# The third layer's gathered rows in fp32 up to TensorE, in place of three bf16 parts

## What was changed

The rows stay fp32. TensorE transposes each column's 96 floats directly from the gathered tile into one of two banks, ScalarE copies 96 x 512 fp32 to SBUF once a step, and a column is two fp32 products with fp32 weights, one with 400 outputs and one with 384. The cuts into parts, their buffers and their semaphores go, and GpSimd takes a chunk's 56 rows in one go. The buffer of a chunk is refilled after its transposes, by the semaphore `transposed2`.

```diff
--- before.py
+++ after.py
@@ -170,7 +170,7 @@
         b32 = sb("b32", [P, F])
 
 
-        wz = [sb(f"wz{q}", [P, WN], BF16) for q in range(2)]
+        wz = sb("wz", [ZW, NA + NB])
         ident_b = sb("ident_b", [P, P], BF16)
         tz = sb("tz", [P, 2, 768])
         hid = sb("hid", [P, 2, 512])
@@ -179,13 +179,7 @@
 
         scales = qtemp[:, 0:4 * JC].rearrange("p (b a j) -> p b a j", b=2, a=2)
         peak = ea[:, 3:5, :].rearrange("p a j -> p (a j)")[:, 0:J + 1]
-        tz_b = tz[:, :, :].rearrange("p b w -> p (b w)").bitcast(BF16).rearrange(
-            "p (b j s e) -> p b j s e", b=2, j=G, s=3)
-
-        parts = ea[:, 4:6, :].rearrange("p a j -> p (a j)")[:, 0:2 * V * 192].bitcast(BF16).rearrange(
-            "p (b j k f) -> p b j k f", b=2, j=3 * V, k=4)
-        rest_f = sb("rest", [P, V * ZW])
-        rest = rest_f[:, :].rearrange("p (j f) -> p j f", f=32)
+        rest_f = sb("rest", [P, 2 * PICKS * NCH + 2])
         NQ = PICKS * NCH
         high_of, low_of = rest_f[:, 0:NQ + 2], rest_f[:, NQ + 2:2 * NQ + 2]
 
@@ -193,7 +187,6 @@
 
         staged = zout[:, :, :].rearrange("p b w -> p (b w)")
         w_f, w_sub = staged[:, 0:WN], staged[:, WN:WN + 2 * NB]
-        w_rest = staged[:, WN + 2 * NB:2 * WN + 2 * NB]
         w121 = staged[:, 2 * WN + 2 * NB:2 * WN + 2 * NB + 1]
 
         lowest = ea[:, 5]
@@ -240,8 +233,6 @@
         shown_p = [bank[q][:, 0:P] for q in range(2)]
         picked_p = [bank[4 + q] for q in range(2)]
 
-        turned01 = bank[0].bitcast(BF16).rearrange("p (j w) -> p j w", j=G)
-        turned2 = bank[1].bitcast(BF16)[:, 0:G * P].rearrange("p (j w) -> p j w", j=G)
         y = psum[:, 2 * 512:8 * 512].rearrange("p (j a w) -> p j a w", j=3, a=2)
         place = (0, 1, 0, 2)
 
@@ -287,13 +278,6 @@
                 return None
             return (i if b == 1 else i - 1, 1 - b, c - 1, s - lag + NG)
 
-        def next_split(b, c, s):
-
-            if isinstance(c, int) and (c == NCH or (c == NCH - 1 and s >= NG - 2)):
-                return None
-            v = s // 2 + 1
-            return (b, c, v) if v < NV else (1 - b, c + 1, 0)
-
         def chunks(eng, body):
 
             for b in range(2):
@@ -441,7 +425,7 @@
                     sp.wait_ge(sem("spread"), 16 * NT * 3)
                 sp.dma_start(dst_rows[:, :].rearrange("p (j w) -> p j w", w=F), spread_rows(b, c)
                              ).then_inc(sem("dst_rows_loaded"), 16)
-                hold(sp, sem("split2"), NV * (c - 1))
+                hold(sp, sem("transposed2"), NG * (c - 1))
                 load_idx(2, b, c)
                 sp.dma_start(zrow(b, ZW)[:, :, ZA:ZE],
                              d["a10"].rearrange("(p j) w -> p j w", j=J)[:, cols(c), :]
@@ -570,29 +554,9 @@
                     take(zrow(b, ZW)[:, j, ZS:ZS + F], table[2], idx[:, b, j:j + 1]
                          ).then_inc(sem(f"gathered2_{b}"), 16)
 
-            def split_rest(b, c, v):
-
-                hold(pool, sem("split2"), c * NV + v)
-                hold(pool, sem("split_high"), c * NV + v + 1)
-                pool.tensor_tensor(rest, zrow(b, ZW)[:, v * V:(v + 1) * V, :].rearrange(
-                    "p j (s f) -> p (j s) f", s=3), parts[:, (b + v) % 2, :, 0, :], ALU.subtract
-                    ).then_inc(sem("split_rest"), 1)
-
-            def split_low(b, c, v):
-
-                hold(pool, sem("split_mid"), c * NV + v + 1)
-                pool.tensor_tensor(parts[:, (b + v) % 2, :, 2, :], rest, parts[:, (b + v) % 2, :, 1, :],
-                                   ALU.subtract).then_inc(sem("split2"), 1)
-
-            def step2(i, b, c, s):
-                if s < -(-JC // TAKES) and not (isinstance(c, int) and c >= NCH - 1):
-                    take_rows(i if b == 0 else i + 1, 1 - b, c + 1, TAKES * s, TAKES * (s + 1))
-                if nxt := next_split(b, c, s):
-                    (split_rest if s % 2 == 0 else split_low)(*nxt)
-            take_rows(0, 0, 0, 0, JC)
-            split_rest(0, 0, 0)
-            split_low(0, 0, 0)
-            steps(pool, step2, 0)
+            def rows2(i, b, c):
+                take_rows(i, b, c, 0, JC)
+            chunks(pool, rows2)
             fix_and_fetch(2)
             for k in (3, 4):
                 gather(k, F, F)
@@ -699,21 +663,6 @@
             root(2)
 
 
-            def split_high(b, c, v):
-
-                if v == 0:
-                    act.wait_ge(sem("ready2"), c + 1)
-                after(act, sem("transposed2"), 2 * (c * NV + v) - 2)
-
-                z = zrow(b, ZW)[:, v * V:(v + 1) * V, :].rearrange("p j (s f) -> p (j s) f", s=3)
-                copy(parts[:, (b + v) % 2, :, 0:4:3, :],
-                     z.unsqueeze(2).broadcast_to([P, 3 * V, 2, 32])).then_inc(sem("split_high"), 1)
-
-            def split_mid(b, c, v):
-
-                act.wait_ge(sem("split_rest"), c * NV + v + 1)
-                copy(parts[:, (b + v) % 2, :, 1, :], rest).then_inc(sem("split_mid"), 1)
-
             def step2(i, b, c, s):
                 at = behind(i, b, c, s, 1)
                 if at:
@@ -723,15 +672,9 @@
                     n = c * NG + s
                     act.wait_ge(sem("transposed2"), n + 1)
                     after(act, sem("column2"), G * (n - 1))
-                    copy(tz_b[:, s % 2, :, 0:2, :].rearrange("p j s e -> p j (s e)"), turned01)
-                    copy(tz_b[:, s % 2, :, 2, :], turned2).then_inc(sem("transposed_copied2"), 1)
+                    copy(tz[0:ZW, s % 2, 0:512], bank[s % 2][0:ZW, :]).then_inc(sem("transposed_copied2"), 1)
                 if at:
                     relu2(at, 2)
-                nxt = next_split(b, c, s)
-                if nxt and s % 2 == 0:
-                    split_high(*nxt)
-                elif nxt:
-                    split_mid(*nxt)
                 if at:
                     relu2(at, 3)
                     _, _, cc, g = at
@@ -759,8 +702,6 @@
 
                 act.wait_ge(sem("summed2"), JC // 2 * (c + 1))
                 act.activation(eo[b][:, :, 0:16], eo[b][:, :, 0:16], ACT.Tanh).then_inc(sem("tanh2"), 1)
-            split_high(0, 0, 0)
-            split_mid(0, 0, 0)
             steps(act, step2, 1)
             tanh2(1, NCH - 1)
 
@@ -918,14 +859,12 @@
                     columns(at, 0)
                 if behind(i, b, c, s, 0):
                     n = c * NG + s
-                    if s % 2 == 0:
-                        pe.wait_ge(sem("split2"), c * NV + s // 2 + 1)
-                    after(pe, sem("transposed_copied2"), n)
+                    if s == 0:
+                        pe.wait_ge(sem("ready2"), c + 1)
+                    after(pe, sem("transposed_copied2"), n - 1)
                     for j in range(G):
-                        for q in range(3):
-                            to = turned01[:, j, q * P:(q + 1) * P] if q < 2 else turned2[:, j]
-                            ins = pe.transpose(to, parts[:, (b + s // 2) % 2, 3 * ((s % 2) * G + j) + q].rearrange(
-                                "p k f -> p (k f)"), ident_b[:, :])
+                        ins = pe.transpose(bank[s % 2][0:ZW, j * P:(j + 1) * P],
+                                           zrow(b, ZW)[:, s * G + j, :], ident[:, :])
                     ins.then_inc(sem("transposed2"), 1)
                 if at:
                     columns(at, 1)
@@ -942,17 +881,11 @@
                         after(pe, sem("act_product2"), m)
                     else:
                         after(pe, sem("product2"), 3 * m + (0, -1, 1)[j])
-                    rows_ = [tz_b[:, g % 2, j, q] for q in range(3)]
-                    for r in range(2):
-                        for q in range(2):
-                            ins = pe.matmul(y[:, place[j], 1, 0:NB], rows_[1 + r],
-                                            wz[q][:, NA + r * NB:NA + (r + 1) * NB],
-                                            start=(r == 0 and q == 0), stop=(r == 1 and q == 1))
-                    ins.then_inc(sem("hidden2"), 1)
-                    for q in range(2):
-                        ins = pe.matmul(y[:, place[j], 0, 0:NA], rows_[0], wz[q][:, 0:NA],
-                                        start=(q == 0), stop=(q == 1))
-                    ins.then_inc(sem("column2"), 1)
+                    turned = tz[0:ZW, g % 2, j * P:(j + 1) * P]
+                    pe.matmul(y[:, place[j], 1, 0:NB], turned, wz[:, NA:NA + NB], start=True, stop=True
+                              ).then_inc(sem("hidden2"), 1)
+                    pe.matmul(y[:, place[j], 0, 0:NA], turned, wz[:, 0:NA], start=True, stop=True
+                              ).then_inc(sem("column2"), 1)
             pe.wait_ge(sem("weights2_ready"), 1)
             steps(pe, step2, 1)
             turn_carry(2)
@@ -1116,12 +1049,10 @@
             for r in range(2):
                 v = w_f[:, NA + r * NB:NA + r * NB + 3 * P]
                 link(stt(v, v, ALPHA * PW_V / 3.0 ** 0.5, w_sub[:, r * NB:r * NB + 3 * P], ALU.mult, ALU.add))
```

(12 more changed lines are left out.)

## The computation

```python
def _forward(x, edge_src, edge_dst, edge_vec, emb, norm, W1, W2):
    xs = jnp.concatenate([x[edge_src, :8], x[edge_dst, :8]], axis=1)
    xv = jnp.concatenate([x[edge_src, 8:].reshape(E, 8, 3), x[edge_dst, 8:].reshape(E, 8, 3)], axis=1)
    y1, y2 = _sph(edge_vec)
    h = 2.0 ** 0.5 * jax.nn.relu(emb @ W1 / 10.0 ** 0.5)              # 16 hidden values per edge
    w = (h @ W2 / 16.0 ** 0.5).reshape(E, 7, MUL, MOUT)               # 7 x 16 x 8 weights per edge
    wa_s, wb_s, wa_g, wb_g, wc, wd, we = [w[:, i] for i in range(7)]
    s_out = PW_S * (einsum('eu,euw->ew', xs, wa_s) + INV_SQRT3 * einsum('eui,ei,euw->ew', xv, y1, wb_s))
    g_out = PW_S * (einsum('eu,euw->ew', xs, wa_g) + INV_SQRT3 * einsum('eui,ei,euw->ew', xv, y1, wb_g))
    v_out = PW_V * (INV_SQRT3 * einsum('eu,ek,euw->ewk', xs, y1, wc) + INV_SQRT3 * einsum('eui,euw->ewi', xv, wd)
                    + einsum('eui,ea,iak,euw->ewk', xv, y2, W3J121, we))
    s_act, gates = TANH_GAIN * tanh(s_out), TANH_GAIN * tanh(g_out)
    edge_ftr = concatenate([s_act, (gates[:, :, None] * v_out).reshape(E, 24)], axis=1) * norm[:, None]
    return segment_sum(edge_ftr, edge_dst, num_segments=N)
```

## The kernel as it stood

| | |
|---|---|
| time, median of 3 runs | 11380.73 us (11374.08 to 11383.29) |
| profiled execution | 11376.16 us, span 11374.2 us |
| mean granted TensorE clock | 0.86 |
| busy: PE, DVE, ACT, POOL | 74%, 66%, 31%, 71% |
| chain of waits: POOL, issue, DVE, PE, ACT | 45%, 21%, 16%, 12%, 5% |

### Its profile

The page is one execution under the profiler, slowest core; times in us unless marked ns, Lnnn a source line. Parts: engine busy times, 40 slices in busy tenths (PEclk is TensorE's granted clock), DMA queues, the critical chain, the costliest instruction groups (busy, mean ns, idle before and its releaser), DMA issues.

```text
span 11374.2 us, 144441 instructions
## 1 busy us (share of the span) xinstructions
PE 8394.7 (74%) x44782; PEld 4707.8 (41%) x44782; DVE 7519.7 (66%) x12934; ACT 3534.0 (31%) x11347; POOL 8100.6 (71%) x8042
## 2 busy tenths in 40 slices
PE   2279999719999922666666666662999996999993
PEld 2245555405555511333333333331555553555552
DVE  9622233137777743999999999995766662666663
ACT  0034333200000002777777777772000001100000
POOL 6777777577777767776767767665777775777776
PEclk9976566559999966999999999996999996999996
DMA  3145454211111111111111111101111110111111
GB/s 129 16 54 69 56 67 62 35 22 32 32 32 32 33 38 24 24 31 25 25 31 24 31 25 25 31 18 26 30 30 30 33 30 22 33 30 31 32 30 27
DMA packets 903857, 399.99 MB, mean 35 GB/s; under 512 B 749673, under 2 KB 874230, under 8 KB 903149
## 3 DMA queue, kind: packets, MB, share of 16 engines
q1 hardware_dynamic: 658730, 269.24, 10.9%
q0 software_dynamic: 244672, 125.53, 7.8%
HBM read 224.25 MB, written 169.99 MB: 35 GB/s over the span
## 4 chain that ended last, share of the span: by engine, by line
POOL 45%; issue 21%; DVE 16%; PE 12%; ACT 5%; DMA 1%; DVEq 1%; ACTq 0%; POOLq 0%; SPq 0%
POOL zin L482 25%; POOL ea L482 6%; PE psum L890 6%; ACT prod L745 4%; POOL fetched L482 4%; DVE prod L1496 3%; DVE att L1506 3%; DVE fetched L1506 3%; PE psum L948 3%; POOL spread L487 3%; POOL dst_rows L482 2%; POOL att L482 2%; POOL qtemp L482 2%; DVE zout L1162 2%; DVE zin L1187 1%
## 5 line engine op out<-in xcount | busy, mean ns | idle before, releaser
L482 POOL DMA_INDIRECT zin<-table,idx x5264 | 5151.4, 979 | 1645.6 <-issue 1524.3
L890 PE MATMUL psum<-zin,dst_rows 128*128 128x448 bf16 (+1 forms) x21168 | 4317.2, 360 | 244.5 <-DVE dst_rows L1282 243.7
L890 PEld LDWEIGHTS psum<-zin,dst_rows 128*128 128x128 bf16 x21168 | 2077.9, 98 | 2146.2 <-DVE dst_rows L1282 257.4
L948 PE MATMUL psum<-wz,tz 128*128 128x400 bf16 x6272 | 1474.9, 362 | 1135.2 <-DVE prod L1496 1132.9
L638 ACT ACTIVATE dst_rows<-ident,rest 128x128 f32<-128x128 f32 x1014 | 407.0, 402 | 4150.7 <-PE psum L881 4131.4
L948 PEld LDWEIGHTS psum<-wz,tz 128*128 128x128 bf16 x6272 | 595.1, 104 | 1754.2 <-DVE prod L1496 1264.3
L1293 DVE TENSOR_TENSOR hid<-psum,dst_rows 128x448 f32<-128x448 f32 (+1 forms) x1008 | 629.6, 625 | 1025.5 <-PE psum L890 1022.5
L745 ACT ACTIVATE prod<-psum,hid 128x48 f32<-128x48 f32 x6272 | 1257.2, 390 | 102.5 <-PE psum L953 82.4
L1496 DVE TENSOR_TENSOR prod<-psum,hid 128x768 f32<-128x768 f32 x1176 | 1081.6, 947 | 222.3 <-ACT hid L755 187.7
L1282 DVE TENSOR_TENSOR dst_rows<-psum,part_row 128x896 bf16<-128x896 f32 x1014 | 1095.2, 1080 | 1.6 <-PE psum L881 1.6
L605 ACT ACTIVATE tz<-psum 128x512 bf16<-128x512 bf16 (+4 forms) x1205 | 854.7, 755 | 742.3 <-PE psum L856 399.2
(11 more groups left out here) (268 smaller groups left out, 8044.0 us busy)
## 6 DMA issues: line engine op xcount, KB each, us to landing
rows<-zout SPq DMA_DIRECT2D x112, 896.0 KB
zin<-table,idx POOLq DMA_INDIRECT x5264
rows<-zout SPq DMA_DIRECT2D x28, 952.0 KB
spread<-ea SPq DMA_DIRECT2D x33, 784.0 KB
zin<-in_a SPq DMA_DIRECT2D x28, 896.0 KB
zin<-spread SPq DMA_DIRECT2D x28, 896.0 KB
dst_rows<-spread SPq DMA_DIRECT2D x28, 896.0 KB
ea<-table,src_idx POOLq DMA_INDIRECT x728
```

Of the source, the lines that this page charges most:

```text
L482: return pool.indirect_dma_start(out=dst, out_offset=None, in_=src, in_offset=bass.IndirectOffsetOnAxis(ap=index, axis=0))
L890: ins = pe.matmul(picked_p[odd][:, 0:n], hot_rows[odd][:, way, :], thirds(k)[third][:, way, :], start=(way == 0 and third == 0), stop=(way ...
L948: ins = pe.matmul(y[:, place[j], 1, 0:NB], rows_[1 + r], wz[q][:, NA + r * NB:NA + (r + 1) * NB], start=(r == 0 and q == 0), stop=(r == 1 ...
```

## A guess before measuring

VectorE was taken to set the third layer's pace at 8.47 us a step, TensorE 12.6 at half clock. A quarter of the time there gives 9.3, 0.85 more times 392, about 330 us: 11700 us, range 11330 to 12700.

## Timing with the edit

Change in run time: +0.9%.

| | before | after |
|---|---|---|
| time, median | 11382.01 us (11374.08 to 11389.59) | 11483.72 us (11478.44 to 11492.42) |
| ratio to before | | 1.009 (95% interval 1.0073 to 1.0108) |
| span of the profiled execution | 11374.2 us | 11480.8 us |
| mean granted clock, whole span | 0.86 | 0.87 |

The changed kernel is 102 us slower. The page of the kernel after: busy time, and three of its rows of 40 slices.

What follows compares the result with a forecast made beforehand.

Steps and rivals of the forecast that it cites:

- VectorE sets the pace, and the work taken from ScalarE and GpSimd is worth nothing: Third layer: VectorE busy 468.60 of 500 us; removed copies and subtractions lie off it, at most about 200 us back.
- A column takes 1.5 us at full clock and 2.9 at half: Third layer, TensorE: fp32 products of 400 and 384 outputs, scaled from 512-element products of 1.00 and 1.89 us.
- At full clock a step takes 8.6 us, for 8.47 before: Third layer: TensorE's 6.6 us fits under VectorE, but a column's way through ScalarE and VectorE makes the step 8.6 us.
- A quarter of the steps' time runs at half clock: Third layer: share expected between the first layer's fp32 work, granted 0.59, and the third layer's bf16 work, granted 0.92.
- The first layer's 0.59: Granted clock of the first layer's fp32 work, shown busy all 400 us; the new stream was expected between it and 0.92.
- A step at half clock takes 12.6 us: Third layer: four columns of 2.9 us and transposes of 1.0 us on TensorE, which then sets the step.
- the prediction's own formula: Mean step of the third layer: 1 / (0.75/8.6 + 0.25/12.6) = 9.3 us, 0.85 more than now.

## Afterwards

### Why the direction was right and the size was not

The prediction said slower, 11700 us in a range of 11330 to 12700; the kernel took 11483.72 us. It forecast 320 us more and 102 came.

**The main cause.** The change makes a column's products 1.32 us instead of 1.00 at full clock and 2.61 instead of 1.95 at half clock, while VectorE, which sets the pace, gains nothing. With everything else of the change in place and the products rounded to single bf16 passes, the kernel took 11185.18 us, 0.983 of before: without the longer product passes the change does not lose. More than half of the loss arises where long columns meet the half clock, after TensorE's waits for VectorE. With 260 small matmuls a chunk filling those waits, so that the granted clock went from 0.92 to 1.00 in the third layer, the changed kernel took 11351.98 us, 132 us less, 0.997 of before. The kernel before gained 0.55% from 72 such fillers a chunk, so the distance between the two fell from 0.90% to 0.29%: about two thirds of the loss come from the half clock by the times, and 2.2 of 4.0 us a chunk by the distances between VectorE's steps. The kernel before with fillers was granted 0.97 and not 1.00, but what it had left of the half clock lay almost all in steps that VectorE's own work fills; full clock could have given it some 0.2 us a chunk more.

**The rest.** Of the remaining 1.8 us a chunk, about 1.2 are at the end of every iteration of the hardware loop (the last two steps of a chunk, compared between chunks with and without such an end), where ScalarE starts 1.2 to 2.5 us late. About 0.6 are the net of the other steps: at full clock, steps in which VectorE has only products and sums take 7.37 us for 6.6 to 7.2, 1.7 us a chunk more, and steps in which VectorE has other work take 1.1 less. This split is arithmetic on traces; no run isolated it. The end of the loop costs the change 1.1 us a chunk without any fillers as well (1.3 for 0.2 before), and it is not an effect of long columns: with single bf16 passes it costs 1.3 too. With only TensorE's part changed and the cuts into parts kept as dead work it costs 0.35, so it goes with what the change took from ScalarE and GpSimd or with their new order. Which of these makes ScalarE start late is open.

**Step by step.**

- *VectorE sets the pace, and the work taken from ScalarE and GpSimd is worth nothing.* Right in the sum. With only TensorE's part of the change made and the cuts kept as dead work, the kernel took 11497.91 us, 1.0093 of before, like the change with its 1.009.
- *A column takes 1.5 us at full clock and 2.9 at half.* Too long: 1.32 and 2.61. The figure was scaled from a first-layer product measured start to start, 1.00 us for 512 elements. The third layer's products, one behind the other, take 4 cycles an output, 0.65 us for 384 at full clock; at that rate 512 would be 0.85 us, so about 0.15 us of the scaled figure was something between that product and the next group.
- *At full clock a step takes 8.6 us, for 8.47 before.* The difference of 0.13 came out, by luck, as it was taken without a sum; its base did not hold. With fillers a step takes 117.8 / 14 = 8.41 us after the change and 116.0 / 14 = 8.29 before it, 0.12 more. But the measured 8.47 already held the kernel's own time at half clock, about 2.5 us a chunk or 70 us in all, and the prediction added the half clock on top of it.
- *A quarter of the steps' time runs at half clock.* This step failed. The granted clock was 0.92 in the third layer before and after. A stretch that is full or half throughout with mean 0.92 is at half clock for 16% of the time, not 25%. The first layer's 0.59 was no guide to this stream, although TensorE was busy for 400 of 400 us there; why it was granted so little was not tested. In the kernel after the clock fell behind a wait of 4.44 us (to 6616.15), and was full again before 6624 us:

```profile
6612.00:6616.00 4.00, 0.00 (x0) 0.00 (x0) 3.93 (x4) 0.34 (x1) 0.00 (x0) 1.00 0.00 0
6616.00:6620.00 4.00, 3.85 (x6) 2.19 (x7) 3.45 (x4) 0.18 (x1) 0.00 (x0) 0.51 0.00 0
6620.00:6624.00 4.00, 4.00 (x9) 2.06 (x8) 1.79 (x2) 2.34 (x13) 0.00 (x0) 0.64 0.00 0
6624.00:6628.00 4.00, 3.25 (x14) 1.82 (x13) 2.80 (x3) 1.95 (x10) 0.00 (x0) 1.00 0.24 19
```

(Length, busy time of TensorE, weight loads, VectorE, ScalarE and GpSimd, then the clock.) The Trainium skill ("TensorE: Matmul & The Clock Gate", section "HAM oscillation — how this bites in real kernels") describes this pattern: a wait between bursts brings the half clock, and the next burst starts slowly. The trace agrees, with 0.51 for the first 4 us behind the wait.
- *A step at half clock takes 12.6 us.* This failed as well. Four columns of 2.61 us and the transposes of 1.0 are 11.4 us of TensorE at half clock. And a step that meets the half clock seldom runs at it throughout: the stretch behind the wait above ends within three columns, and the two places of the chunk where steps with only products and sums meet the half clock most took 8.7 and 9.7 us in the mean, 10.1 at most.

Put together, 16% in place of 25% in the prediction's own formula gives 1 / (0.84/8.6 + 0.16/12.6) = 9.06 us a step, 230 us more in 392 steps. With 8.41 in place of 8.6 it is 8.88 us, 160 us more. To reach the measured 8.75 (122.5 / 14), 0.28 more than before and 111 us in all, the step at half clock has to be about 11 us in place of 12.6. So the share of time at half clock was the largest error, about 110 us, then the step at full clock with about 70 and the step at half clock with about 50. That the direction came out right is the mechanism and not luck: TensorE's longer columns at half clock are more than half of the loss. What the prediction did not name at all is the end of the loop's iterations, 1.1 of the 4.0 us a chunk.

### What to carry to other kernels

When an engine off the bottleneck gets more work, ask which of its waits still hide it, at full and at half clock: the average busy share (65% before and 77% after here) said there was room, and most of the loss sat in five of 14 steps. Keep apart how often TensorE is at half clock and how long a step at half clock is, and read both from the stage's own trace and not from another stage. A measured base already holds the half clock that the kernel meets; add only what the change brings. Work in TensorE's idle time can pay: 72 useless matmuls a chunk made the kernel before 0.55% faster.

### What the runs showed that was not expected

- With products of single bf16 passes TensorE was busy for 950 of 2000 us and was granted 0.50 throughout, while VectorE was busy for 97%: the kernel that never left half clock in the third layer was the fastest, 11185.18 us.
- That kernel took 112.5 us a chunk, with VectorE busy for nearly all of it, and the kernel before 118.5; so about 6 us a chunk of the kernel before went to its six products a column and the cuts into parts together. No run takes the two apart.
- Computing the fourth column of a step before the third lowered the granted clock of the layer from 0.92 to 0.89 in both kernels, with the same work on TensorE: the order of work and waits changes the clock.
- At the end of an iteration of the hardware loop ScalarE stood still for 1.2 to 2.9 us in the changed kernel and its variants without the cuts, put down to "issue", which is time in which it waited for nothing that the profile shows.
